# Four-tap convolution in full against three half convolutions combined by VectorE

**Trace summary.** How to read it: one execution, slowest core, us unless ns; L and a number is a source line. 1 busy time by engine, 2 the same in 40 slices (tenths; PEclk the granted TensorE clock), 3 DMA queues, 4 the chain that set the end, 5 groups by cost and what they waited for, 6 DMA issues and landing times.

```text
span 359.2 us, 13072 instructions
## 1 busy us (share of the span) xinstructions
PE 341.9 (95%) x5852; PEld 279.0 (78%) x5852; DVE 243.6 (68%) x369; ACT 96.0 (27%) x215; POOL 135.3 (38%) x282
## 2 busy tenths in 40 slices
PE   4899999999999999999999999899999999899994
PEld 3567899999999999999999999533376642567672
DVE  4684878888879889788888798833434398702262
ACT  1462002504224025024132050100051279412200
POOL 4438766849889350060051001329002079100001
PEclk9999999999999999999999999999999999899998
DMA  7913000000201203003013643332000000041023
GB/s 240 226 42 100 4 3 2 3 4 24 68 2 32 62 2 76 17 9 83 2 40 81 150 89 76 74 94 79 3 2 2 2 3 0 9 94 27 4 90 149
DMA packets 11688, 18.55 MB, mean 52 GB/s; under 512 B 3760, under 2 KB 4272, under 8 KB 11504
## 3 DMA queue, kind: packets, MB, share of 16 engines
q1 hardware_dynamic: 11056, 16.66, 18.4%
q10 hardware_dynamic: 576, 1.05, 0.8%
HBM read 6.13 MB, written 2.10 MB: 23 GB/s over the span
## 4 chain that ended last, share of the span: by engine, by line
PE 89%; DVE 4%; DMA 2%; issue 1%; POOL 1%; ACT 1%; POOLq 0%; SPq 0%; DVEq 0%; ACTq 0%
PE ps L911 56%; PE ps L1020 8%; PE ps L1130 5%; PE ps L1155 5%; PE ps L983 3%; PE ps L1061 3%; PE ps L1081 2%; DMA X<-in_x 2%; PE ps L965 2%; PE ps L1114 2%; PE ps L1051 1%; DVE UB L1184 1%; PE ps L977 1%; DVE S L1354 0%; DVE ST L1180 0%
## 5 line engine op out<-in xcount | busy, mean ns | idle before, releaser
L911 PE MATMUL ps<-WHI,HI 32*128 32x512 f32 x1152 | 147.5, 385 | 0.5 <-DVE PQ L1188 0.5
L911 PE MATMUL ps<-WHI,LO 32*128 32x512 f32 x1152 | 147.4, 385 | 0.0
L911 PE MATMUL ps<-WLO,HI 32*128 32x512 f32 x1152 | 146.7, 384 | 0.0
L911 PEld LDWEIGHTS ps<-WHI,HI 32*128 32x128 f32 x1152 | 131.0, 183 | 1.5 <-DVE PQ L1188 0.6
L911 PEld LDWEIGHTS ps<-WHI,LO 32*128 32x128 f32 x1152 | 130.5, 183 | 1.8 <-issue 1.0
L911 PEld LDWEIGHTS ps<-WLO,HI 32*128 32x128 f32 x1152 | 130.7, 183 | 1.0
L1218 DVE TENSOR_TENSOR PROD<-ps,PT 128x512 f32<-128x512 f32 x128 | 85.1, 684 | 27.6 <-PE ps L911 27.6
L1226 DVE TENSOR_REDUCE RED<-PROD 128x64 f32<-128x1024 f32 x64 | 78.1, 1220 | 2.2
L551 POOL TENSOR_TENSOR LO<-UB,HI 128x630 fp32r<-128x630 f32 (+1 forms) x24 | 34.8, 1478 | 62.9 <-ACT HI L769 54.3
L805 ACT ACTIVATE SUMS<-TURN 32x128 f32<-32x128 f32 x112 | 34.5, 308 | 52.9 <-DVE TURN L1234 51.7
L769 ACT ACTIVATE HI<-UB 128x630 fp32r<-128x630 f32 (+1 forms) x24 | 15.8, 723 | 92.4 <-PE ps L911 83.9
(11 more groups left out here) (266 smaller groups left out, 304.8 us busy)
## 6 DMA issues: line engine op xcount, KB each, us to landing
SK<-X SPq DMA_DIRECT2D x104, 64.0 KB, 2.0
RA<-in_w SPq DMA_DIRECT2D x12, 192.0 KB, 5.3
out_x<-OT SPq DMA_DIRECT2D x8, 256.0 KB, 2.1
SK<-X SPq DMA_DIRECT2D x4, 384.0 KB, 5.2
YQ<-IMG SPq DMA_DIRECT2D x16, 66.0 KB, 2.2
X<-in_x ACTq DMA_DIRECT2D x4, 256.0 KB, 5.7
X<-in_x SPq DMA_DIRECT2D x4, 256.0 KB, 5.4
W2A<-in_w2a SPq DMA_DIRECT2D x4, 144.0 KB, 2.4
```

The lines of the kernel that those rows point to most:

```text
L911: ins = pe.matmul(product_bank(n), strip_pixels(m, b, g, tap), wt[32 * b:32 * b + 32, tap, :], start=(i == 0), stop=(i == PROD_TAPS - 1))
```

**Starting point.**

| | us |
|---|---|
| median of 3 runs | 360.82 (359.58 to 361.24) |
| profiled execution, own time | 361.2 |
| its span on the core | 359.2 |
| PE busy | 341.9 (95%) |
| DVE busy | 243.6 (68%) |
| POOL busy | 135.3 (38%) |
| ACT busy | 96.0 (27%) |
| mean granted TensorE clock | 0.991 |
| chain of waits: PE | 89% |
| chain of waits: PE L1020, second convolution | 8% |

**Reference program.**

```python
def _L1_conv_ref(x, weights, tap_offsets):        # offsets are (0..2) + 0.4 in y and x
    xp = jnp.pad(x, ((0, 0), (0, 0), (1, 1), (1, 1)))
    taps = [_bilinear_tap(xp, tap_offsets[k, 0], tap_offsets[k, 1], H, W) for k in range(9)]
    return jnp.einsum('kbiyx,oik->boyx', jnp.stack(taps, 0), weights)
...
x = x + _L1_conv_ref(_layernorm(x), ...)           # mean and deviation over each sample's channel
```

**Modification.** The taps of two rows are combined as in a fast short convolution. With even image rows E, odd rows O and tap rows w0 to w3, TensorE forms for every group of 8 row pairs three half products: "even" (w0 and w2 on every second row), "odd" (w1 and w3 on the other rows) and "both" (w0+w1 and w2+w3 on the sums of row pairs). An even output row is even + odd; an odd output row is both - odd - even of the row pair below. VectorE does these additions straight into X. GpSimd adds the pairs of rows (SXA, SXB), and SyncE and ScalarE copy them shifted into SSA and SSB like SK. The borders of SK are done in four parts, and the order of the twelve half products is SET_ORDER. The loads of W2A and W2B are issued once seven strips of layer one are finished. The filler matmuls L983 between the convolution and L1051 are split into 4 and 3, where 5 stood together, with a wait for VectorE between them, and the memsets of CP, HP and HQ wait for the eighth half product.

```diff
-EDGE_ROWS = ((1, 11), (11, 56), (56, SROWS))
+EDGE_ROWS = ((1, 19), (19, 35), (35, 51), (51, SROWS))
+SET_ORDER = tuple((j, i) for j in range(2) for i in range(3)) + ((2, 0), (2, 1), (3, 0), (3, 1), (2, 2), (3, 2))
+NGR = 4
+GP = H // 2 // NGR
+SPART = H // 4 + 1
...
-        WE = sb("WE", [P, 4, C])[0]
+        WE = sb("WE", [P, 6, C])[0]
...
+        SSA, _, ssa_end = sb("SSA", [P, B, SPART * W], at=pq_at)
...
+        SXA = sb("SXA", [P, 2, CH // 2])[0]
...
-        W4 = sb("W4", [P, B, 4, C])[0]
+        W4 = sb("W4", [P, B, 6, C])[0]
...
+        SSB, _, ssb_end = sb("SSB", [P, B, SPART * W], at=re_at)
...
+        SXB, _, sxb_end = sb("SXB", [P, 4, CH // 2], at=hp_at)
...
+        def pair_rows(m):
+
+            return m.rearrange("p (r t c) -> p r t c", t=2, c=W)
+
+        def load_sums(queue, to, r0, source, n, signal):
+
+            for b in range(B):
+                for g in range(4):
+                    a = r0 * W + 1 - g
+                    a0, a1 = max(a, 0), min(a + n * W, SPART * W)
+                    queue.dma_start(to[32 * g:32 * g + 32, b, a0:a1], source[32 * b:32 * b + 32, a0 - a:a1 - a]).then_inc(signal, 16)
+
+        def sum_edges(m, g, n):
+
+            c0, c1 = ((0, 1), None, (W - 1, W), (W - 2, W))[g]
+            p = slice(32 * g, 32 * g + 32)
+            to = m[p, :, 0:n * W].rearrange("p b (r c) -> p b r c", c=W)[:, :, :, c0:c1]
+            return to, M4[p, :].rearrange("p (b r c) -> p b r c", r=1, c=1).broadcast_to([C, B, n, c1 - c0])
+
...
                 for b in (0, 2, 3):
                     load_stack(sp, b, k, k + 1, raw_in[k])
+                if k == 1:
+                    sp.wait_ge(mix_ready, 1)
+                    sp.wait_ge(pairs_summed, 1)
+                    load_sums(sp, SSA, 0, SXA[:, 0, :], 4, sums_in[0])
+                if 1 <= k < NCH // 2:
+                    sp.wait_ge(pairs_summed, k + 1)
+                    load_sums(sp, SSA, 4 * k, SXA[:, k % 2, :], 4, sums_in[k])
             sp.wait_ge(lo_done, 3 * NCH)
             load_stack(sp, 1, 0, EARLY, raw_in_u)
+            sp.wait_ge(tile_done, B * STRIP_T * (NCH - 1))
+            for g in range(4):
+                p = slice(32 * g, 32 * g + 32)
+                sp.dma_start(W2A[p, :, :].rearrange("p (x d) n -> p x (d n)", x=3), w2a.rearrange("(x c) d n -> c x (d n)", x=3)).then_inc(w_l2, 16)
+                sp.dma_start(W2B[p, :, :].rearrange("p (x d) o -> p x (d o)", x=3), w2b[:, g, :, :].rearrange("(x c) d o -> c x (d o)", x=3)).then_inc(w_l2, 16)
+            sp.wait_ge(pairs_summed, NCH // 2 + 1)
+            load_sums(sp, SSA, 2 * NCH, SXA[:, 0, :], 1, sums_in[NCH // 2])
             for k in range(EARLY, NCH):
                 sp.wait_ge(x1_done, k + 1)
                 for b in range(B):
                     load_stack(sp, b, k, k + 1, raw_in[k])
-            for g in range(4):
-                p = slice(32 * g, 32 * g + 32)
-                sp.dma_start(W2A[p, :, :].rearrange("p (x d) n -> p x (d n)", x=3), w2a.rearrange("(x c) d n -> c x (d n)", x=3)).then_inc(w_l2, 16)
-                sp.dma_start(W2B[p, :, :].rearrange("p (x d) o -> p x (d o)", x=3), w2b[:, g, :, :].rearrange("(x c) d o -> c x (d o)", x=3)).then_inc(w_l2, 16)
...
+                if k <= NCH // 2:
+                    n = 4 if k < NCH // 2 else 1
+                    if k >= 2:
+                        gp.wait_ge(sums_in[k - 2], 16 * 16)
+                    gp.wait_ge(x1_done, k + 1)
+                    xp = pair_rows(xs)
+                    gp.tensor_tensor(SXA[:, k % 2, 0:n * W].rearrange("p (r c) -> p r c", c=W), xp[:, 0:n, 0, :], xp[:, 0:n, 1, :], ALU.add).then_inc(pairs_summed, 1)
...
-            step(gp.tensor_tensor(WES[:, :], WE[:, 0, :], WE[:, 1, :], ALU.add))
-            step(gp.tensor_tensor(WES[:, :], WES[:, :], WE[:, 2, :], ALU.add))
-            gp.tensor_tensor(WES[:, :], WES[:, :], WE[:, 3, :], ALU.add).then_inc(w1_mixed, 1)
+            step(gp.tensor_tensor(WE[:, 4:6, :], WE[:, 0:4:2, :], WE[:, 1:4:2, :], ALU.add))
+            gp.tensor_tensor(WES[:, :], WE[:, 4, :], WE[:, 5, :], ALU.add).then_inc(w1_mixed, 1)
...
+            def late_pairs(k0, k1):
+
+                xp = pair_rows(X[:, k0 * CH:k1 * CH])
+                to = SXB[:, k0 - NCH // 2:k1 - NCH // 2, :].rearrange("p k (r c) -> p (k r) c", c=W)
+                gp.tensor_tensor(to, xp[:, :, 0, :], xp[:, :, 1, :], ALU.add).then_inc(late_pairs_summed, 1)
+
+            gp.wait_ge(tile_done, B * NT)
+            gp.wait_ge(x1_done, NCH - 1)
+            late_pairs(NCH // 2, NCH - 1)
             rstd(2)
             gp.wait_ge(means_ready, 1)
-            gp.wait_ge(raw_in[0], 16 * 12)
-            gp.wait_ge(raw_in[1], 16 * 12)
+            for k in range(3):
+                gp.wait_ge(raw_in[k], 16 * 12)
             gp.wait_ge(raw_in_u, 16 * 4)
             for i, g in enumerate((0, 2, 3)):
                 gp.tensor_copy(*stack_edges(g, *EDGE_ROWS[0])).then_inc(first_edges, 1)
             gp.wait_ge(deviations_ready, 1)
             gp.tensor_tensor(MR4[:, :], M4[:, :], R4[:, :], ALU.mult).then_inc(means_scaled, 1)
             gp.wait_ge(means_scaled, 1)
+            gp.wait_ge(x1_done, NCH)
+            late_pairs(NCH - 1, NCH)
             def edges(part):
 
                 for i, g in enumerate((0, 2, 3)):
                     gp.tensor_copy(*stack_edges(g, *EDGE_ROWS[part])).then_inc(edges_by_pool, 1)
                     gp.wait_ge(edges_by_pool, 3 * (part - 1) + i + 1)
 
-            gp.wait_ge(raw_in_u, 16 * 4)
-            for k in range(EARLY):
+            for k in (3, 4):
                 gp.wait_ge(raw_in[k], 16 * 12)
-            gp.wait_ge(raw_in[EARLY], 16 * 16)
             edges(1)
             clear_border(IMG)
+            gp.wait_ge(raw_in[EARLY - 1], 16 * 12)
+            gp.wait_ge(raw_in[EARLY], 16 * 16)
+            edges(2)
             gp.wait_ge(raw_in[NCH - 1], 16 * 16)
-            edges(2)
+            edges(3)
             gp.tensor_copy(*stack_rows(H + 1, SROWS)).then_inc(edges_by_pool, 1)
             gp.wait_ge(far_known, 1)
             far = gp.value_load(FARN[0:1, 0:1], min_val=0, max_val=1)
             with gp.If(far > 0):
                 gp.wait_ge(far_over, 1)
+            gp.wait_ge(conv1_done, 8)
+            gp.wait_ge(late_sums_in, 16 * 16)
             for m in (CP[:, :], HP[:, :, :], HQ[:, :, :]):
                 gp.memset(m, 0.0).then_inc(zeroed, 1)
...
             for b in (2, 3):
                 act.activation(W4[:, b, :, :], WE[:, :, :], ACT.Copy, scale=R4[:, b:b + 1]).then_inc(scaled_by_scalar, 1)
+            for k in range(5):
+                act.wait_ge(sums_in[k], 16 * 16)
+            for g in (0, 2, 3):
+                act.activation(*sum_edges(SSA, g, SPART), ACT.Copy, scale=2.0).then_inc(sum_edges_done, 1)
+            act.wait_ge(late_pairs_summed, 2)
+            load_sums(act, SSB, 0, SXB[:, :, :].rearrange("p k n -> p (k n)"), 16, late_sums_in)
+            act.wait_ge(late_sums_in, 16 * 16)
+            for g in (0, 2, 3):
+                act.activation(*sum_edges(SSB, g, SPART - 1), ACT.Copy, scale=2.0).then_inc(sum_edges_done, 1)
+            act.activation(SSB[:, :, (SPART - 1) * W:SPART * W], M4[:, :].rearrange("p (b n) -> p b n", n=1).broadcast_to([P, B, W]), ACT.Copy,
+                           scale=2.0).then_inc(sum_edges_done, 1)
...
-            pe.wait_ge(raw_in[0], 16 * 12)
             pe.wait_ge(scaled_by_vector, 2)
             pe.wait_ge(scaled_by_scalar, 2)
-            for k in range(NCH):
-                if k + 1 < NCH:
-                    pe.wait_ge(raw_in[k + 1], 16 * (12 if k + 1 < EARLY else 16))
-                if k == 1:
-                    pe.wait_ge(edges_by_pool, 3)
-                if k == EARLY:
-                    pe.wait_ge(edges_by_pool, 7)
-                if k >= 4:
-                    pe.wait_ge(x2_done, k - 3)
-                for y in range(4):
+
+            def stack_products(bank, j, taps, n=GP, c0=0):
+
+                for y in taps:
                     for b in range(B):
-                        a = (k * CR + y) * W
-                        ins = pe.matmul(ps[k % 4][32 * b:32 * b + 32, :], W4[:, b, y, :], SK[:, b, a:a + CH], start=(y == 0), stop=(y == 3))
-                ins.then_inc(conv1_done, 1)
-                if k == 0:
-                    pe.wait_ge(means_scaled, 1)
-                    for b in range(B):
-                        ins = pe.matmul(ps[5][32 * b:32 * b + 32, 2 * B:2 * B + 1], WES[:, :], MR4[:, b:b + 1], start=True, stop=True)
-                    ins.then_inc(const_summed, 1)
+                        r = 2 * GP * j + y
+                        ins = pe.matmul(ps[bank][32 * b:32 * b + 32, c0:c0 + n * W], W4[:, b, y, :],
+                                        SK[:, b, :].rearrange("p (r c) -> p r c", c=W)[:, r:r + 2 * n - 1:2, :], start=(y == taps[0]), stop=(y == taps[1]))
+                return ins
+
+            for j, i in SET_ORDER:
+                bank = 3 * (j % 2) + i
```

(157 more changed lines are left out.)

**Forecast.** TensorE bounded the stage before; VectorE was to become the limit, ending near 257.3 us, with a 1.9 us tail to L1051 near 259.2 instead of 264.57. So 360.8 - 5.3 = 355.5 us, range 353.9 to 358.5.

**After the run.** Change in run time: +0.63%.

The changed kernel takes 362.89 us (median of 8 runs, 361.40 to 363.43) where the kernel before, beside it, takes 360.23 us (359.40 to 361.38). The ratio is 1.0063 with a 95% interval of 1.0043 to 1.0082: slower, by about 2.3 us (the ratio compares means, 362.61 and 360.35 us). Executions more than 1.5% above the fastest of their kernel are in the medians of this document, but not in its ratios. The profiled execution took 362.9 us, its span is 361.0 us.

What follows compares the result with a forecast made beforehand.

Steps and rivals of the forecast that it cites:

- the tail: From the last statistics to L1051: coefficients on VectorE, filler and weight sums of TensorE beside them; 1.9 us, forecast to stay.
- the prediction's sum: Total of the forecast's changes up to the start of L1051, 259.2 instead of 264.57 us: -5.3 us.
- The price: The 361.5 us forecast if SSB's copies and SyncE's last 16 shared engines, both took twice as long and the clock fell.
- The fall of the clock in the gap: Lower clock in the gap if SSB came late; part of the case priced at 361.5 us; slower had chance 0.04.
- the delay: SSB filled near 255 instead of 250.8 us, if its 16 copies and SyncE's last 16 shared engines and took twice as long.

**Why the prediction was wrong.**

The prediction was 355.5 us, 5.3 us under the kernel before, with a range of 353.9 to 358.5. Measured were 362.89 us, against 360.23 for the kernel before.

**The main cause** is that SyncE's queue was full: the copies of the last raw chunk, which TensorE needs, began 7.3 us after the chunk was ready, and TensorE stood idle for 4.75 us. The queue issues its transfers in order, one in 0.6 to 0.7 us. The changed kernel gave it 80 more, the pair sums into SSA, 56.3 us in all, and pulled 7.4 us of weight loads ahead of the last two raw chunks. Before, the queue spent this long waiting for chunks of X (the queue's waits of the kernel before: us in total, times, longest):

```profile
SPq L402 <- POOL X L539: 74.8, 5, 18.9
SPq L402 <- DVE X L1260: 1.7, 1, 1.7
```

The changed kernel's has one long wait left, at the front, and a wait of 0.9 us ahead of the weight loads; otherwise it works without a break:

```profile
SPq L423 <- POOL X L589: 18.8, 1, 18.8
SPq L521 <- PE ps L993: 0.9, 1, 0.9
```

Its timeline ahead of the stage:

```profile
186.64 21.52 SPq L423 DMA_DIRECT2D SK<-X  x28
208.21 1.89 SPq L521 DMA_DIRECT2D W2A<-in_w2a  x1
...
215.61 11.47 SPq L435 DMA_DIRECT2D SSA<-SXA  x16
227.13 22.90 SPq L423 DMA_DIRECT2D SK<-X  x32
```

The room was 76.5 us and 63.7 of it were given away. Of the rest, 18.8 us lay at the front, where nothing could use them, so at the end the queue was short. The last raw chunk was ready at 230.2 us and its first copy was issued at 237.50, 7.3 us late. The copies took 12.5 us instead of about 10, as ScalarE's copies into SSB ran beside them, and landed at 252.5 instead of 242.7 us. TensorE needed them and the borders behind them by 249.6 and got them at 254.39. That wait cost 4.75 us and half clock behind it 1.6. With the 16 transfers of the last row of sums taken off the queue (GpSimd wrote zeros there, so one row of sums was missing) and all else as in the changed kernel, the last copies began at 229.75 us, the wait was gone and the time 355.93 us, a ratio of 0.9873 where the changed kernel has 1.0063: 1.9%, 6.8 us. That run shows the cause; ScalarE's copies still ran beside the raw ones in it. Not all of the 6.8 us need be the queue's: in the profile of the changed kernel the stage also began at half clock, behind a wait of 0.6 us for ScalarE's scaling of the weights, which cost 1.5 us, and in the profile of the run with the shorter queue it did not.

Point by point:

- 96 matmuls and 8 small ones were to take 20.9 us where 128 took 27.7: right. In the run with the row of sums left out, TensorE worked on the stage from 233.62 to 254.64 us without a gap, 21.0 us; it began 0.2 us later than before, where 0.1 had been forecast.
- VectorE was to become the limit and end near 257.3 us: not quite. In that run its last statistics began at 255.55 and ended at 256.2, right behind TensorE. Where nothing was waited for, operations of full size began 0.59 to 0.78 us apart, some before the one ahead had ended, and the 29 of them took 19.1 us where the prediction had added up 20.6. They ended 1.1 us before the forecast, and 0.9 of it was lost in the tail, 2.8 us instead of 1.9: with fillers 4 and 3, the weight sums and a wait between them TensorE reached the next convolution 4.4 us after its last half product, not 3.5, and TensorE, not the statistics, set that start. It came at 259.03 us, where 259.2 had been forecast.
- GpSimd's pair sums were to fit in its idle time: right. The sum of three chunks took 1.81 us, in a stretch where GpSimd had idled 1.97, and the power for the deviation began 0.08 us behind its input, as before.
- The earlier weight loads were to free nothing on the path: true, and they cost nothing alone: in the kernel before, with the loads early, the ratio was 1.0015 (0.9993 to 1.0036). Behind 80 more transfers they took slack that the last raw chunk needed. This is the step that failed: the prediction's sum has no term for the last raw chunk, as if its 16 copies still began when it was ready, and never asks what the queue has in front of them. They began 7.3 us late, and a wait of 4.75 us and 1.6 us of half clock stood where the sum had nothing.
- The time was to be 361.5 us if the copies into SSB and SyncE's shared their engines and both took twice as long. The price was close by luck and the mechanism half right. The two did share: the DMA share was 1.06 in 240 to 249 us, and a wait and the fall of the clock came. But the wait was for the last raw chunk and not for SSB, whose copies had landed at 251.6 us (250.8 was forecast without sharing). The forecast's pace of 0.55 us a copy was too low as well: the last 16 copies of the kernel before ran from 229.85 to 239.91 us, 0.63 each, and ScalarE's 16 took 12.29 us, 0.77 each. With SSB's copies left out the wait was still 3.25 us of 4.75 and the time 359.41 us, a ratio of 0.9968: by the ratios sharing and the clock lost with it are 3.4 us of the loss, and with the late start alone the kernel is still 3.5 us slower than the 355.93 us with the shorter queue. The Trainium skill, "DMA: Bandwidth & Descriptors", "Issuing engines are not separate DMA queues", says that transfers issued by different engines run on the same 16 engines and interleave, and that issuing from several saves only the time to issue. The trace agrees: beside ScalarE's copies the last 16 of SyncE took 12.5 us to issue, about 10 alone.
- The fall of the clock in the gap was named and priced together with the delay. The runs separate it: with ten filler matmuls in the wait TensorE still could not go on before 252.90 us, 5.4 us after the half products ahead, the 48 matmul records behind it took 3.86 us instead of 5.48, and the ratio fell from 1.0063 to 1.0020. The Trainium skill, "TensorE: Matmul & The Clock Gate", "What's actually happening", says that the low clock is the rest state and activity lifts it; that agrees with the 0.50 granted behind the idle stretch.

What stays open is the spread. With the weight loads put back behind the raw chunks nine executions lay between 356.9 and 361.5 us and one at 363.2, with the last chunk's copies 1.3 us late in the profile; with them behind SSB's copies as well one took 355.9 and the others 359.2 to 361.8. Two profiles of this last kernel show waits of 1.39 and 3.55 us for the last raw chunk, after a queue that was 2.3 us later in the second. So the chunk is on the edge there, and a wait long enough costs clock too; why the queue's pace differs from one execution to the next no run shows. With one filler matmul more ahead of the stage the ratio was 0.9946, where it was 1.0021 without it; that the clock at the start of the stage has a share in the spread is argued from this and not shown, as no profile of the two kernels has half clock there. The kernel before falls into two groups as well: beside the changed kernel four executions took 359.4 to 359.6 us and four 360.8 to 361.4. Its profile, of an execution of 361.2 us, has a granted clock of 0.91 to 0.92 in 300 to 320 us and nine fillers that took 5.84 us; the kernel with only the weight loads early, in an execution of 359.57 us, has 1.00 there and 4.15 us for the same fillers.

**What to carry to other kernels.**

A queue that issues transfers is an engine like the others: where a change adds transfers to it, add their number times the time to issue one to what stands ahead of the next transfer that somebody waits for, and compare it with the idle time that the queue has there, not with its idle time in all. Here a row of 8 KB cost as much of it as a chunk of 64 KB, so a copy of one row in 16 pieces is a bad bargain. Nearly all of a saving of 6.8 us of TensorE's work went with one wait of 4.75 us, since 1.6 us of half clock followed it.

**What the runs showed of the hardware.**

- The time to issue a transfer hardly depended on its size: 16 copies of 8 KB (one row of sums) took 11.47 us of SyncE's queue, and 13.6 to 14.2 where they stood right behind four copies of 384 KB that kept the DMA share near 1.0; 16 of 32 KB 10.8 and 11.2, and 16 of 64 KB about 10. From issue to landing the copies of 32 and 64 KB and most of 8 KB took 1.8 to 2.0 us at the median with one queue at work.
- With SyncE and ScalarE both issuing, 64 KB copies landed 3.1 us after their issue at the median over the last two chunks, 128 KB ones 4.4, and the DMA share stood at 1.06 to 1.08 in 237.4 to 249 us.
- An idle stretch of TensorE of 4.75 us was followed by a granted clock of 0.50; one of 3.25 us in the kernel without SSB's copies was not (1.00), and one of 3.55 us was followed by 48 records in 5.55 us, one of 3.82 us by 48 in 5.15, where they take 3.86 at full clock. In the changed kernel and in the one without SSB's copies the stage also began at half clock, behind a wait of 0.6 us, and in five other profiles with the same wait it did not.
